# Layer 0 attention: one of four head groups gets its exponentials and row sums from ScalarE alone

### Which function is being tuned?

```python
att1 = einsum('bhtd,bhsd->bhts', q, k) * scale
att2 = einsum('bhtd,tsd->bhts', q, embk[rel])
att = where(causal, att1 + att2, -inf)
att = softmax(att, axis=-1)
y = einsum('bhts,bhsd->bhtd', att, v) + einsum('bhts,tsd->bhtd', att, embv[rel])
out = y @ Wproj + bproj
```

### Which lines change?

ScalarE handles the last of the four groups (`LONE`) by itself: for each of the two blocks of a step one activation reads the scores from PSUM, adds the negated maximum as its bias, takes the exponential into `prob` and writes the row sums through `accum_out`. VectorE's subtraction, ScalarE's in-place exponential and VectorE's row sums cover three groups. The next scores and the transposes wait for a new semaphore `lone` besides the old ones, and so does the inversion of the sums. In ScalarE's list the two activations stand after the first unit of copies of step m-1 and before the other units.

```diff
--- before.py
+++ after.py
@@ -600,7 +600,8 @@
         turned, copied, rel_done, rel_masked = sem("turned"), sem("copied"), sem("rel_done"), sem("rel_masked")
         inv_copied, y_ready, projd, gated, added = (sem(n) for n in ("inv_copied", "y_ready", "projd", "gated", "added"))
         summed, inv_ready, inv_spread, inv_turned = (sem(n) for n in ("summed", "inv_ready", "inv_spread", "inv_turned"))
-        folded = sem("folded")
+        folded, lone = sem("folded"), sem("lone")
+        LONE = GROUPS - 1
         block = ctx.enter_context(nc.Block())
         PAIRS = NP * B
         STEPS = PAIRS + NP + 1
@@ -651,10 +652,10 @@
 
             return slice(QUADRANT * p, QUADRANT * (p + 1))
 
-        def split(ap, m):
+        def split(ap, m, groups=GROUPS):
 
             n = keys(m)
-            return view(ap, 0, [[2 * T, GROUPS], [n, 2], [1, n]])
+            return view(ap, 0, [[2 * T, groups], [n, 2], [1, n]])
 
         @block.sync
         def _(sp):
@@ -709,6 +710,7 @@
                     pe.wait_ge(a.diag_ready, b + 1)
                     pe.wait_ge(a.rel_ready, b + 1)
                 wait(pe, subbed, m)
+                wait(pe, lone, 2 * m)
                 for s in range(2):
                     for p in range(GROUPS):
                         seen = n - BLOCK * (1 - s)
@@ -734,6 +736,7 @@
                 n = len(units(m))
                 half = (n + 1) // 2
                 pe.wait_ge(expd, m + 1)
+                pe.wait_ge(lone, 2 * (m + 1))
                 for u in range(part * half, min(n, half + part * half)):
                     t = turns(m) + u
                     if t >= 2:
@@ -841,8 +844,8 @@
                 dve.tensor_reduce(neg_max[:, m % 2, :, :], split(ps_s[:, 0, :], m), AX.X, ALU.max, negate=True).then_inc(maxed, 1)
                 dve.wait_ge(maxed, m + 1)
                 wait(dve, turned, turns(m - 1) if m >= 2 else 0)
-                dve.tensor_tensor(split(prob[:, m % 2, 0, :], m), split(ps_s[:, 0, :], m),
-                                  view(neg_max[:, m % 2, :, :], 0, [[2, GROUPS], [1, 2], [0, n]]), ALU.add).then_inc(subbed, 1)
+                dve.tensor_tensor(split(prob[:, m % 2, 0, :], m, LONE), split(ps_s[:, 0, :], m, LONE),
+                                  view(neg_max[:, m % 2, :, :], 0, [[2, LONE], [1, 2], [0, n]]), ALU.add).then_inc(subbed, 1)
 
             def mask(m):
                 u = m // 2
@@ -855,10 +858,12 @@
             def row_sums(m):
                 b, j = place(m)
                 dve.wait_ge(expd, m + 1)
-                dve.tensor_reduce(row_sum[:, b % 2, :, 2 * j:2 * j + 2], split(prob[:, m % 2, 0, :], m), AX.X, ALU.add).then_inc(summed, 1)
+                dve.tensor_reduce(row_sum[:, b % 2, 0:LONE, 2 * j:2 * j + 2], split(prob[:, m % 2, 0, :], m, LONE),
+                                  AX.X, ALU.add).then_inc(summed, 1)
 
             def invert(b):
                 dve.wait_ge(summed, NP * (b + 1))
+                dve.wait_ge(lone, 2 * NP * (b + 1))
                 dve.reciprocal(row_inv[:, b % 2, :, :], row_sum[:, b % 2, :, :]).then_inc(inv_ready, 1)
 
             def normalize(b):
@@ -887,12 +892,22 @@
         def _(act):
             def exp(m):
                 act.wait_ge(subbed, m + 1)
-                p_ = split(prob[:, m % 2, 0, :], m)
+                p_ = split(prob[:, m % 2, 0, :], m, LONE)
                 act.activation(p_, p_, ACT.Exp).then_inc(expd, 1)
 
-            def copy(m):
-                j, t = m % NP, turns(m)
-                for unit in units(m):
+            def lone_exp(m):
+                b, j = place(m)
+                n = keys(m)
+                act.wait_ge(maxed, m + 1)
+                wait(act, turned, turns(m - 1) if m >= 2 else 0)
+                for s in range(2):
+                    act.activation(prob[:, m % 2, LONE, s * n:(s + 1) * n], ps_s[:, LONE, s * n:(s + 1) * n], ACT.Exp,
+                                   bias=neg_max[:, m % 2, LONE, s:s + 1],
+                                   accum_out=row_sum[:, b % 2, LONE, 2 * j + s:2 * j + s + 1]).then_inc(lone, 1)
+
+            def copy(m, first, last):
+                j, t = m % NP, turns(m) + first
+                for unit in units(m)[first:last]:
                     act.wait_ge(turned, t + 1)
                     for row, to, n, ch, s in unit:
                         act.activation(probT[to:to + n, store(m, ch), :, (2 * j + s) % 4, :],
@@ -910,7 +925,11 @@
             for m in range(STEPS):
                 b, j = place(m)
                 if exists(m - 1):
-                    copy(m - 1)
+                    copy(m - 1, 0, 1)
+                if exists(m):
+                    lone_exp(m)
+                if exists(m - 1):
+                    copy(m - 1, 1, NP)
                 if exists(m):
                     exp(m)
                 if j == 0 and b >= 2:
```

### What did one profiled run look like?

The page is one execution under the profiler, slowest core; times in us unless marked ns, Lnnn a source line. Parts: engine busy times, 40 slices in busy tenths (PEclk is TensorE's granted clock), DMA queues, the critical chain, the costliest instruction groups (busy, mean ns, idle before and its releaser), DMA issues. The chain is left out here.

```text
span 1327.5 us, 40495 instructions
## 1 busy us (share of the span) xinstructions
PE 1071.1 (81%) x16542; PEld 844.5 (64%) x16542; DVE 888.7 (67%) x1685; ACT 710.9 (54%) x1524; POOL 520.5 (39%) x595
## 2 busy tenths in 40 slices
PE   5679989899989864687876597999975679999864
PEld 4467777777777753576766354555545568888762
DVE  4579999999999867300000486899866836766655
ACT  5544555555545453434344573777755446666554
POOL 5232343342442110477776101121120048888750
PEclk9989999999999976889999697999997779999996
DMA  6622222232220020355556500000004056656657
GB/s 205 191 45 45 49 44 51 45 52 43 45 49 13 4 57 25 106 164 161 148 163 183 137 1 0 1 2 1 1 2 112 1 169 190 182 175 186 180 156 194
DMA packets 151304, 118.76 MB, mean 89 GB/s; under 512 B 37552, under 2 KB 128912, under 8 KB 150608
## 3 DMA queue, kind: packets, MB, share of 16 engines
q1 hardware_dynamic: 142032, 97.54, 29.0%
q0 software_dynamic: 9088, 18.63, 4.5%
HBM read 98.18 MB, written 21.00 MB: 90 GB/s over the span
## 5 line engine op out<-in xcount | busy, mean ns | idle before, releaser
L1904 ACT ACTIVATE act_x_m<-ps_h_x_m,fc_bias_x_m 128x256 f32<-128x256 f32 (+1 forms) x480 | 186.1, 450 | 159.3 <-PE ps_h_x_m L1862 154.7
L1862 PE MATMUL ps_h_x_m<-x_T_x_m,fc_x_m 128*128 128x256 f32 (+1 forms) x960 | 205.5, 365 | 4.6 <-issue 1.9
L898 ACT ACTIVATE probT<-ps_t 128x512 f32<-128x512 f32 (+1 forms) x208 | 118.7, 594 | 149.7 <-PE ps_t L742 148.5
L1862 PEld LDWEIGHTS ps_h_x_m<-x_T_x_m,fc_x_m 128*128 128x128 f32 x960 | 167.3, 196 | 24.4 <-issue 4.5
L2012 POOL DMA_INDIRECT x_rows_x_m<-h_dram,token_m x142 | 140.0, 986 | 107.9 <-POOLq L1569 68.4
L2022 POOL DMA_INDIRECT y_dram<-y_x_m,dest_m x142 | 140.5, 989 | 64.3 <-issue 39.1
L1881 PE MATMUL ps_o_x_m<-proj_x_m,act_x_m 128*128 128x128 f32 x1136 | 145.0, 281 | 4.5 <-DVE act_x_m L1926 4.5
L1881 PEld LDWEIGHTS ps_o_x_m<-proj_x_m,act_x_m 128*128 128x128 f32 x1136 | 137.2, 197 | 5.6 <-DVE act_x_m L1926 5.5
L1948 DVE TENSOR_TENSOR y_x_m<-ps_o_x_m,out_rows_m 128x256 f32<-128x256 f32 (+1 forms) x40 | 15.8, 395 | 175.5 <-PE ps_o_x_m L1881 170.5
L841 DVE TENSOR_REDUCE neg_max<-ps_s 128x8 f32<-128x512 f32 (+1 forms) x64 | 95.1, 1485 | 25.6 <-PE ps_s L727 24.2
L891 ACT ACTIVATE prob<-prob 128x512 f32<-128x512 f32 (+1 forms) x64 | 81.3, 1271 | 35.8 <-DVE prob L844 35.8
(11 more groups left out here) (300 smaller groups left out, 2051.2 us busy)
## 6 DMA issues: line engine op xcount, KB each, us to landing
q_spread<-q_dram SPq DMA_DIRECT2D x256, 64.0 KB
fc_x_m<-L_ffn_c_fc SPq DMA_DIRECT2D x40, 256.0 KB
proj_x_m<-L_ffn_c_proj SPq DMA_DIRECT2D x40, 256.0 KB
fc_x_m<-L_ffn_Wi SPq DMA_DIRECT2D x40, 256.0 KB
fc_x_m<-L_ffn_Wg SPq DMA_DIRECT2D x40, 256.0 KB
proj_x_m<-L_ffn_Wo SPq DMA_DIRECT2D x40, 256.0 KB
got_m<-y_dram SPq DMA_DIRECT2D x32, 256.0 KB, 5.0
h_dram<-h_rows_m SPq DMA_DIRECT2D x16, 256.0 KB, 2.3
```

Source lines behind the costliest of these rows:

```text
L898: act.activation(probT[to:to + n, store(m, ch), :, (2 * j + s) % 4, :], ps_t[row:row + n, t % 2, :].rearrange("p (g c) -> p g c", g=GROUPS ...
L1862: m = pe.matmul(ps_h[:, l, g, f % 2, 0:w], fc[:, slot, l, f * P:(f + 1) * P], x_T[:, slot % 2, 0:w], start=True, stop=True)
L1904: m = act.activation(out[:, slot % 2, f, 0:w], ps_h[:, l, g, f % 2, 0:w], ACT.Tanh if l else ACT.Gelu, scale=0.5 if l else 1.0, bias=fc_bi ...
```

### What were the times without the change?

| what | value |
|---|---|
| median of three executions | 1328.51 us |
| the profiled execution: its time, its span | 1329.27 us, 1327.5 us |
| TensorE (PE) busy | 1071.1 us, 81% of the span |
| VectorE (DVE) busy | 888.7 us, 67% |
| ScalarE (ACT) busy | 710.9 us, 54% |
| stretch 180.00 to 369.50 us: PE, DVE, ACT busy | 174.20, 178.87, 99.77 of 189.50 us |
| TensorE clock granted in that stretch | 0.99 |

### What was predicted before the run?

VectorE and TensorE were taken to limit the kernel by turns where the change acts. A likeliest net loss of 0.4 us a batch, times 16, is 6.4 us and gives 1335 us, range 1319 to 1347 us.

### Did it help?

Slower: a run takes 1.0% more time than it did.

The changed kernel takes 1341.58 us (median of ten executions, 1339.76 to 1347.15) against 1328.68 us before, a ratio of 1.0101 with a 95% interval of 1.0084 to 1.0118. The profiled execution took 1341.27 us.

The account below looks back on a forecast made before the run.

Parts of the forecast that it names:

- The shorter subtraction would save up to 15 us: TensorE's waits for VectorE's subtraction: 0.53 of 1.19 us after the widest step, all 0.41 us after the second; at most 15 us.
- The large exponential of the widest step would start later and eat that gain: Widest step: copies stand behind two wider exponentials, delaying the other groups' large exponential and the waiting transposes; eats the 0.53 us.
- The second step would lose 0.4 to 0.8 us a batch: Second step: new exponentials behind ScalarE's two copies end near 197.0 us, 0.4 us after TensorE had started; loss 0.4 to 0.8 us.
- The accumulator reads, allowed at 0.1 to 0.2 us each: ScalarE's writing out of the row sums after each new exponential: can only add time, allowed 0.1 to 0.2 us each.
- Times 16, and nothing else: Whole kernel: each batch costs 0.1 to 0.9 us more, likeliest 0.4 us; times 16 batches that is 6.4 us.

### Why the direction was right and the size was not

The prediction was 6.5 us slower (1335 us); the kernel became 12.9 us slower (1341.58 us, ratio 1.0101). The time lies in the range that was given, and the loss is twice what was forecast. What slows the steady batch was foreseen; the step that failed is the sum over the whole kernel, which counted nothing but steady batches.

**The main cause.** TensorE's next scores wait for ScalarE's two new activations, and in the second step of each batch these stand in ScalarE's list behind two copies of the step before, which cannot start until TensorE has made their transposes. In the batch shown, the maximum that the activations need was ready at 198.09 us, the copies ended at 199.68 us, and TensorE waited 1.20 us. With those two activations put ahead of the copies in that step, and nothing else moved, the kernel took 1331.75 us against 1330.97 us for the kernel before on the same occasion (ratio 0.9994, 0.997 to 1.0018): no loss that the interval shows, with the same instructions. The Trainium skill, "PSUM — Partial Sum Buffer", section "Engine vs sequencer instructions", says that ScalarE's queue is strictly first in, first out; the trace agrees, with the activation starting at 199.71 us, 1.62 us after its maximum.

**The shorter subtraction would save up to 15 us: right in kind, too large.** After a widest step TensorE's wait for VectorE fell from 1.19 to 0.77 us in the batches shown, 0.42 us where 0.53 us was forecast. With the last group's work left out of ScalarE, so that nothing is given back there, the kernel took 1320.21 us against 1330.97 us (0.9926), 0.7% faster.

**The large exponential of the widest step would start later and eat that gain: partly.** The four copies now follow the new activations, the exponential starts when they end, and the transposes wait for it. Over the attention the wait after a widest step shrank by 6.7 us and the wait of the transposes grew by 4.8 us (2.6 to 7.4 us). A gain of 1.9 us stays where none was forecast.

**The second step would lose 0.4 to 0.8 us a batch: right in the batch that was read, a little more over all.** In the batch that the forecast was read from, the wait went from 0.41 to 1.20 us, 0.79 us. In the whole execution it went from 6.2 to 19.9 us, 13.7 us or 0.86 us a batch, because six of the sixteen batches had had no wait there before and wait 1.0 to 1.2 us now. The activations themselves were priced well (363 ns against 377 ns). The Trainium skill, "ScalarE: Activation LUTs", section "What ACT_TABLE_LOAD costs", gives 280 ns plus 0.833 ns an element for an activation with a bias operand, which makes an estimate of 387 ns here; the trace has 24 ns less.

**The accumulator reads, allowed at 0.1 to 0.2 us each: about right, but left out of the likeliest value.** The 0.4 us a batch held likeliest is the price of the two activations alone. Without the accumulator the kernel took 1339.41 us, 0.45% slower than before instead of 1.0%, so in the order as made the reads are about half of the loss. They lengthen the wait behind the copies from 1.01 to 1.20 us, and the growth of the transposes' wait is theirs too: without them it is 3.0 us. They are not what makes the activations late, as the loss is gone with all of them kept and the order changed.

**Times 16, and nothing else: the step that failed.** The sum took the loss of one steady batch, 0.4 us, times 16. The steady batch was near the mark: a batch without a gap rose from 23.69 to 24.19 us, 0.50 us. That is partly luck, as the second step lost more than the 0.4 us and the widest step gave about 0.1 us back. The fourteen batches between the second and the last widest step took 3.5 us more than before in one execution of the change and 7.1 us more in another, where 14 times 0.4 us makes 5.6 us. What the sum left out is the beginning of the attention and all that comes behind it:

- From the first scores to the second widest step the kernel before took 45.79 us, the change 50.00 and 49.44 us in its two executions: 4.2 and 3.7 us more, where two batches at 0.4 us make 0.8 us. With the new activations ahead of the copies in the second step it took 46.05 us, so most of this hangs on the same order. Part of it is read from the traces alone: 1.45 us is the first step, where TensorE now waits behind the load of the exponential's table, and between the first two widest steps TensorE's granted clock was 0.88 and 0.87 where it had been 0.93; both are still there in the reordered kernel.
- The phases behind the attention, which the change does not touch, added 3.8 and 2.3 us, where the sum had nothing. Of this, 0.9 us is the routing and 1.7 us a group of eight matmuls in the first expert block, both at a lower granted clock than before in both executions.

**What stays open.** Why the clock in the first expert block rose later was not found; it did so in the reordered kernel too, whose attention ended only 0.3 us later than before. Another 1.2 us behind the attention came in one execution and not in the other. The gaps of TensorE without a visible cause come to 8.6 us over the attention before and 4.3 us after in the first pair of traces. In a second execution most of them stand before the same instructions (1.00 us at 242.16 us and 0.70 us at 242.06 us in the kernel before); they move when the program changes, and they were not traced to a cause.

### What carries over to other kernels?

When work moves to an engine that has idle time, look at what stands ahead of it in that engine's list at the moment when its input is ready, and not at the engine's share of busy time: ScalarE was busy for 54% of the span before the change and 55% after, and still late by 1.62 us where it counted. New work that another engine waits for belongs ahead of work whose own input comes later, if nobody is waiting for that yet. And a wait taken from a timeline holds for that batch; the total over all instances of the instruction says how often it is there. A loss in the steady part is not the whole either: the first pass and the phases behind, which no steady batch shows, made 8.0 of the 12.0 us here in one execution and 6.0 of 12.5 us in another.

### What did the runs show of the hardware?

An activation that writes out its accumulator is followed by a second instruction, ACTIVATION_READ_ACCUMULATOR, of 199 ns in the mean, which overlaps its neighbours: two activations of 128x128 with their reads took 0.80 us from 199.71 us, and 0.62 us without them.

TensorE's granted clock in the first expert block rose one group of matmuls later in the changed kernel, from 0.53 in 563.10 to 566.79 us to 1.00 in the groups that followed. The group before it had run at the half clock in both kernels. The group was at half clock in all four traced executions that have ScalarE's new activations (3.63 to 3.75 us) and at full clock in the three that do not (1.97 us): 1.7 us in code that nobody touched. The end of the attention does not decide it: it was 0.3 us later than before in one of the four, and 10.0 us earlier in one of the three.
